# A fused cross-attention and MoE-style FFN: the first tile in float32, split weights from the second on

**Trace summary.** One profiled execution on the slowest core, in us unless ns is written; L12 is line 12 of the kernel. 1 busy time (PEld: TensorE's weight loads), 2 busy tenths in 40 slices (PEclk: granted clock), 3 DMA queues, 4 the chain that ended last, 5 costly groups with the idle time before them and its releaser, 6 DMA issues.

```text
span 632.8 us, 7958 instructions
## 1 busy us (share of the span) xinstructions
PE 538.8 (85%) x2637; PEld 252.7 (40%) x2637; DVE 395.9 (63%) x1133; ACT 240.7 (38%) x340; POOL 199.6 (32%) x242
## 2 busy tenths in 40 slices
PE   1306636599989999999999999999999999999993
PEld 0103213244444444444454444444444444444441
DVE  6946576477867747685857476767565656563311
ACT  5366537544334333334344342342524242423110
POOL 3301021303835131654441413563514141411110
PEclk9999657699999999999999999999999999999997
DMA  8512530211211232021212311111212121111101
GB/s 284 181 67 66 167 133 0 83 26 35 50 34 34 50 97 55 25 60 25 51 34 50 101 42 42 40 44 26 59 25 60 26 58 26 41 26 35 25 18 41
DMA packets 61753, 37.10 MB, mean 59 GB/s; under 512 B 49168, under 2 KB 49680, under 8 KB 61712
## 3 DMA queue, kind: packets, MB, share of 16 engines
q1 hardware_dynamic: 61712, 36.59, 21.4%
HBM read 20.72 MB, written 4.19 MB: 39 GB/s over the span
## 4 chain that ended last, share of the span: by engine, by line
PE 72%; DVE 11%; ACT 8%; issue 6%; POOL 1%; DMA 1%; SPq 0%; POOLq 0%; DVEq 0%; ACTq 0%
PE gate L906 30%; PE up L906 27%; PE even L936 10%; DVE x L1136 3%; PE odd L888 2%; ACT gate_up_hi L600 2%; ACT gate_up_hi L613 2%; DVE gate_up_lo L1303 1%; ACT L659 1%; DVE ctx_m L1058 1%; PE even L860 1%; PE odd L860 1%; DMA ctx_in<-in_ctx 1%; ACT L663 1%; PE turn L826 1%
## 5 line engine op out<-in xcount | busy, mean ns | idle before, releaser
L675 ACT ACTIVATE silu<-gate,w_back 128x512 f32<-128x512 f32 x80 | 55.0, 688 | 194.9 <-PE gate L906 194.7
L906 PE MATMUL gate<-gate_up_hi,zT_hi 128*128 128x512 f16 x320 | 124.9, 390 | 0.0
L906 PE MATMUL gate<-gate_up_lo,zT_hi 128*128 128x512 f16 x320 | 124.7, 390 | 0.0
L906 PE MATMUL gate<-gate_up_hi,zT_lo 128*128 128x512 f16 x320 | 124.2, 388 | 0.0
L906 PE MATMUL up<-gate_up_hi,zT_hi 128*128 128x512 f16 x320 | 121.3, 379 | 0.0
L906 PE MATMUL up<-gate_up_lo,zT_hi 128*128 128x512 f16 x320 | 121.3, 379 | 0.0
L906 PE MATMUL up<-gate_up_hi,zT_lo 128*128 128x512 f16 x320 | 121.3, 379 | 0.0
L1232 DVE SCALAR_TENSOR_TENSOR part<-up,coef,silu 128x256 f32<-128x256 f32 x128 | 55.9, 478 | 54.2 <-PE up L906 53.9
L547 POOL TENSOR_TENSOR hid<-hid,part 128x256 f32<-128x256 f32 x48 | 34.8, 725 | 162.9 <-DVE part L1232 162.7
L531 POOL TENSOR_TENSOR gain<-var,minus_half 128x1 f32<-128x1 f32 x16 | 11.3, 703 | 138.9 <-DVE neg_mean L1150 138.9
L906 PEld LDWEIGHTS gate<-gate_up_hi,zT_lo 128*128 128x128 f16 x320 | 32.0, 100 | 40.1 <-issue 4.1
(11 more groups left out here) (156 smaller groups left out, 824.8 us busy)
## 6 DMA issues: line engine op xcount, KB each, us to landing
ctx_in<-in_ctx SPq DMA_DIRECT2D x16, 256.0 KB, 3.7
...
stage<-in_L_ffn_w_up SPq DMA_DIRECT2D x3, 1024.0 KB, 5.1
stage<-in_L_ffn_w_gate SPq DMA_DIRECT2D x2, 1024.0 KB, 8.2
ctx_in<-in_L_ffn_w_gate SPq DMA_DIRECT2D x2, 1024.0 KB, 5.1
stage<-in_L_ffn_shared_w_gate SPq DMA_DIRECT2D x1, 1024.0 KB, 7.5
stage<-in_L_ffn_shared_w_up SPq DMA_DIRECT2D x1, 1024.0 KB, 9.8
```

What stands on the lines that cost most here:

```text
L675: nc.scalar.activation(silu[:, k % 2, :], gate_ps[k % 2][:], ACT.Silu, scale=w_back[:, n:n + 1]).then_inc(silu_done, 1)
L906: mm = nc.tensor.matmul(ps[:], zT[a][:, t % 2, kc, :], wgu[w][:, n - 1 + i, kc, :], start=(m == 0), stop=(m == 3 * KC - 1))
```

**Old kernel.**

| | us |
|---|---|
| median of 3 runs | 636.28 (633.89 to 636.39) |
| the profiled execution | 634.54 |
| its span, first to last instruction | 632.8 |
| PE busy | 538.8 (85%) |
| DVE busy | 395.9 (63%) |
| ACT busy | 240.7 (38%) |
| POOL busy | 199.6 (32%) |

**Reference program.**

```python
# quantisation to fp8 grids: x in blocks of 1x128, ctx in blocks of 128x128
x = x + einsum('emk,enk->emn', quant(layernorm(x)), quant(ctx))
xt = layernorm(x)                                  # (2048, 512)
probs = softmax(xt @ w_router)                     # 128 experts
topk_p, topk_idx = top_k(probs, 4)
topk_w = topk_p / (sum(topk_p) + EPS)
basis = silu(xt @ w_gate).reshape(T, 8, 256) * (xt @ w_up).reshape(T, 8, 256)
p = amplitudes[..., 0]**2 + amplitudes[..., 1]**2
mix = p / (sum(p) + EPS)                           # (128, 8)
mixed = einsum('tek,tki->tei', mix[topk_idx], basis)
out = sum over e of (mixed @ w_down) * topk_w * expert_scale[topk_idx]
out += (silu(xt @ shared_w_gate) * (xt @ shared_w_up)) @ shared_w_down
x = x + out
```

**Patch.** Tile 0 is computed from float32 operands. z of tile 0 is made only as `y2` in float32, transposed in float32 (`turn_z32`), kept in `z32T` (in the room of one of the two output tiles), and multiplied with the weights as they landed in their staging slots (`route32`, `pair32`): four float32 matmuls for each 512 x 512 block instead of twelve float16 ones. Tile 0's scales become constants. Tiles 1 to 15 use the split weights as before, and tile 1 is now the one that waits for them (`wait_ready` in `pair` and `route` for t = 1).

A staging slot may be loaded anew only when its chunk has been split and tile 0 has used it (`wait_first_tile`). There are seven slots: two new ones (`LENT`) lie in the room of the split chunks 9 and 10, which therefore wait for chunks 5 and 6. Both halves of a chunk lie side by side in one tensor `wgu` for that. The groups are chunks 0 to 2, then pairs of chunks. The high halves of chunks 4, 6 and 8 are made by POOL (`ON_POOL`, a `split_w` on POOL with a `tensor_scalar`) instead of ACT. The down chunk is split before 9 and 10, and 9, 10 and the low half of the down chunk are split inside tile 1's lists. Flips and spreads of the groups stand between the matmuls of `pair32`. The layer norm's chain on DVE has four steps, and `z_lo` counts a semaphore of its own.

```diff
@@ -90,10 +90,13 @@
     CHUNKS = 2 + 2 * (PAIRS + 1)
     DOWN = CHUNKS - 1
-    GROUPS = [(0, 1)] + [(n, min(n + 2, CHUNKS)) for n in range(1, CHUNKS, 2)]
+    GROUPS = [(0, 3)] + [(n, min(n + 2, CHUNKS)) for n in range(3, CHUNKS, 2)]
     assert IS == CW and D == CW and E == P and NB == 4 and KPC == 2 and KC == 4
-    SLOT = {1: 0, 2: 1, 3: 2, 4: 3, 5: 4, 6: 0, 7: 1, 8: 2, 9: 4, 10: 0, DOWN: 3}
+    SLOT = {1: 0, 2: 1, 3: 2, 4: 3, 5: 5, 6: 6, 7: 4, 8: 0, 9: 1, 10: 2, DOWN: 3}
+    ORDER = list(range(9)) + [DOWN, 9, 10]
+    LENT = {9: 5, 10: 6}
+    ON_POOL = (4, 6, 8)
...
-        wgu = [sb(f"gate_up_{h}", [P, 2 * (PAIRS + 1), KC, CW], F16) for h in ("hi", "lo")]
+        wgu = sb("gate_up", [P, 2 * (PAIRS + 1), 2, KC, CW], F16)
...
+        for n in LENT:
+            stage.append(wgu[:, n - 1].rearrange("p h c w -> p (h c w)").bitcast(F32))
...
+        z32T = y_out[:, 0].rearrange("p (c n) -> p c n", c=KC)
...
+        def wait_first_tile(eng, n):
+
+
+            p = (n - 1) // 2 - 1
+            eng.wait_ge((gate_full, up_full)[(n - 1) % 2], use(0, p) + 1)
...
                 if slot_before(n):
                     wait_ready(sp, slot_before(n))
+                    wait_first_tile(sp, slot_before(n))
...
-            load_chunk(3)
-            load_chunk(4)
-            load_chunk(5)
+            for n in (3, 4, 5, 6):
+                load_chunk(n)
             load_x(2)
-            for n in (6, 7, 8, DOWN, 9, 10):
+            for n in (7, 8, 9, 10, DOWN):
                 load_chunk(n)
-            wait_ready(sp, 9)
+            wait_ready(sp, 7)
+            wait_first_tile(sp, 7)
...
+            def split_w(n):
+                wait_scale(pool, n)
+                nc.gpsimd.tensor_scalar(w_part(0, n), w_staged(n), w_scale[:, n:n + 1], None, ALU.mult
+                                        ).then_inc(w_hi_pool, 1)
...
-            for t in range(TILES):
+            rstd_of(2)
+            split_w(4)
+            rstd2_of(1)
+            split_w(6)
+            mix_parts(0, 0)
+            round_x(2)
+            mix_parts(0, 1)
+            split_w(8)
+            mix_parts(0, 2)
+
+            for t in range(1, TILES):
                 b = t // NB
                 front, ahead = t + 1 < TILES, t + 2 < TILES
                 early, late = ctx_turns(t)
-                if t >= 1:
-                    mix_parts(t - 1, 3)
+                mix_parts(t - 1, 3)
...
+                if n in LENT:
+                    wait_ready(act, LENT[n])
+                    wait_first_tile(act, LENT[n])
...
-                wait_at(act, ln_step, LN_STEPS * t)
+                if t == 1:
+                    act.wait_ge(turned0, turn_of(HI, "z", 0) + 1)
+                elif t > 1:
+                    act.wait_ge(z_lo_done, t - 1)
                 nc.scalar.activation(y2[:], x2[:, t % 3, :], ACT.Identity, bias=shift2[:], scale=gain2[:]
                                      ).then_inc(y2_done, 1)
-                if t >= 1:
+                if t == 0:
+                    return
+                if t >= 2:
                     wait_z_turned(act, t - 1, HI)
                 nc.scalar.activation(z[0][:], x2[:, t % 3, :], ACT.Identity, bias=shift2[:], scale=gain2[:]
                                      ).then_inc(z_hi_done, 1)
+
+            def keep_z32():
+                act.wait_ge(turned0, turn_of(HI, "z", 0) + 1)
+                nc.scalar.copy(z32T.rearrange("p c n -> p (c n)"), turn_ps[0][:]).then_inc(kept0, 1)
...
             norm1(0)
+            scale_ctx(2)
             sum_w(0)
-            scale_ctx(2)
+            sum_w(1)
+            sum_w(2)
+            keep_ctx(0)
             scale_ctx(3)
-            sum_w(1)
-            for c in range(2):
-                keep_ctx(c)
+            sum_w(3)
+            keep_ctx(1)
+            keep_ctx(2)
             keep_x(0)
-            for c in range(2, NB):
-                keep_ctx(c)
+            keep_ctx(3)
             split_w(0)
-            sum_w(2)
             split_w(1)
-            split_w(2)
             norm1(1)
-            sum_w(3)
             sum_w(4)
             norm2(0)
-            keep_z(0)
+            split_w(2)
+            keep_z32()
+            sum_w(5)
+            sum_w(6)
+            silus(0, -1)
+            keep_x(1)
+            exps(0)
             split_w(3)
-            split_w(4)
-            exps(0)
-            sum_w(5)
-            silus(0, -1)
+            sum_w(7)
+            keep_weight(0)
             abs_shared(0)
-            sum_w(6)
-            keep_weight(0)
-            keep_x(1)
             split_w(5)
+            sum_w(8)
             silus(0, 0)
-            split_w(6)
-            sum_w(7)
-            sum_w(8)
+            norm1(2)
             norm2(1)
             split_w(7)
+            keep_z(1)
             silus(0, 1)
-            split_w(8)
             sum_w(9)
-            keep_z(1)
+            silus(0, 2)
             sum_w(10)
-            norm1(2)
-            split_w(9)
-            silus(0, 2)
-            split_w(10)
+            sum_w(DOWN)
             exps(1)
-            sum_w(DOWN)
+            keep_weight(1)
             silus(0, 3)
             split_w(DOWN)
-            keep_weight(1)
             for t in range(1, TILES):
                 front, ahead = t + 1 < TILES, t + 2 < TILES
@@ -744,7 +779,11 @@
                     keep_x(2)
                 silus(t, -1)
                 h_hi(t - 1)
+                if t == 1:
+                    split_w(9)
                 silus(t, 0)
+                if t == 1:
+                    split_w(10)
...
+            def turn_z32():
+                pe.wait_ge(y2_done, 1)
+                bank_free(HI, "z", 0)
+                for kc in range(KC):
+                    mm = nc.tensor.transpose(turn_ps[0][:, kc * P:(kc + 1) * P], y2[:, kc * P:(kc + 1) * P], ident32[:])
+                mm.then_inc(turned0, 1)
+
+            def route32():
+                pe.wait_ge(kept0, turn_of(HI, "z", 0) + 1)
+                wait_staged(pe, 0)
+                pe.wait_ge(att_step, ATT_STEPS)
+                for kc in range(KC):
+                    mm = nc.tensor.matmul(odd_ps[:, 0:E], z32T[:, kc, :], y_out[:, 1, kc * E:(kc + 1) * E],
+                                          start=(kc == 0), stop=(kc == KC - 1))
+                mm.then_inc(logit_full, 1)
+
+            def pair32(p, between={}):
+
+
+                k, n = use(0, p), chunk(p)
+                for i, (ps, full) in enumerate(((gate_ps[k % 2], gate_full), (up_ps[k % 2], up_full))):
+                    for kc in range(KC):
+                        if KC * i + kc in between:
+                            between[KC * i + kc]()
+                        if kc == 0:
+                            pe.wait_ge(kept0, turn_of(HI, "z", 0) + 1)
+                            wait_staged(pe, n + i)
+                            wait_at(pe, (silu_done, up_read)[i], k - 1)
+                        mm = nc.tensor.matmul(ps[:], z32T[:, kc, :], w_staged(n + i)[:, kc * CW:(kc + 1) * CW],
+                                              start=(kc == 0), stop=(kc == KC - 1))
+                    mm.then_inc(full, 1)
...
             turn_ctx(0)
+            flip_w(0)
+            spread_w(0)
             turn_ctx(1)
+            turn_ctx(2)
             turn_x(0)
-            turn_ctx(2)
-            flip_w(0)
             turn_ctx(3)
-            spread_w(0)
             for kc in range(KC):
                 attend(0, kc)
-            flip_w(1)
-            spread_w(1)
-            flip_w(2)
-            spread_w(2)
-            turn_z(0, HI)
-            turn_z(0, LO)
-            route(0)
-            pair(0, -1)
-            turn_weight(0)
-            coefs(0)
-            turn_x(1)
-            flip_w(3)
-            spread_w(3)
-            pair(0, 0, {4: lambda: attend(1, 0), 5: lambda: attend(1, 1), 6: lambda: attend(1, 2)})
-            attend(1, 3)
-            flip_w(4)
-            spread_w(4)
-            pair(0, 1)
-            turn_z(1, HI)
-            turn_z(1, LO)
-            flip_w(5)
+            turn_z32()
+            route32()
+            pair32(-1, {1: lambda: flip_w(1), 4: lambda: spread_w(1), 6: lambda: [turn_x(1), attend(1, 0)]})
+            pair32(0, {2: lambda: [attend(1, 1), flip_w(2)], 4: lambda: spread_w(2), 5: lambda: attend(1, 2),
+                       7: lambda: [turn_weight(0), attend(1, 3)]})
+            pair32(1, {2: lambda: coefs(0), 5: lambda: flip_w(3), 7: lambda: spread_w(3)})
+            pair32(2, {5: lambda: [turn_z(1, HI), turn_z(1, LO)]})
+            pair32(3, {0: lambda: route(1), 1: lambda: flip_w(4), 4: lambda: spread_w(4), 5: lambda: flip_w(5)})
             spread_w(5)
-            route(1)
-            pair(0, 2)
-            flip_w(6)
-            spread_w(6)
             turn_weight(1)
-            pair(0, 3)
...
             scale_ctx(0)
+            scale_ctx(1)
             mask_ctx(0)
-            scale_ctx(1)
             mask_ctx(1)
```

(98 more changed lines are left out.)

58 lines of the change are left out of this document (26 added, 32 removed).

**Estimate beforehand.** TensorE was taken to bound tiles 1 to 15, waits on weight preparation the head. Tile 0's 52.8 us put `coefs(1)` at 92; with tile 1 at 39, `coefs(2)` came 32 us earlier: 634.5 - 32 = 602.5, said 603, range 590 to 622.

**After the run.** The kernel now needs 3.7% less time.

The changed kernel takes 611.9 us (median of 4 runs, 611.48 to 612.36) where the kernel before takes 635.83 us in the same comparison: a ratio of 0.963, interval 0.961 to 0.965. That is 23.9 us less; forecast were 603 us, some 33 less. The sign and most of the mechanism held.

| | before | forecast | after |
|---|---|---|---|
| `route32` starts (us) | – | 39.1 | 38.28 |
| `coefs(1)`, end of tile 0 | 129.99 | 92 | 98.24 |
| `coefs(2)`, end of tile 1 | 162.89 | 131 | 139.97 |
| tile 1 alone | 32.9 | 39 | 41.7 |
| tile 2 alone | 36.4 | 36.4 | 36.2 |

What follows compares the result with a forecast made beforehand.

Steps and rivals of the forecast that it cites:

- the transpose: PE's float32 transpose of 128 columns, 0.11 us against 0.055 in 16-bit, taken to price a float32 matmul at 0.86 us.
- cheap float32: Rival: float32 matmuls in tile 0 at 0.43 us each, `coefs(1)` near 86, 597 us; chance 0.06.
- low clock: Rival: float32 matmuls in tile 0 don't raise the clock, about 5 us gained, 629 us; chance 0.07.
- slower: Rival: low clock and both weight loads exposed, 2.37 us per float32 matmul in tile 0, 656 us; chance 0.05.
- (a): Tile 0, pair -1: `attend(1,0)` directly follows `turn_x(1)` and waits for `keep_x(1)`, 0.7 us.
- (b): Tile 0: `spread_w(2)` waits for DVE's `lane_w(2)`, queued behind `pick(0)`, which POOL's `split_w(4)` holds off, 2.2 us.
- (c): Tile 0: `turn_z(1)` waits for `z_lo(1)`, behind `lo_w(5)`, 0.4 us.
- (d): Tile 0: `flip_w(4)` waits for `sum_w(10)`, held by `lo_w(6)` and `silus(0,2)`, 1.9 us.
- (e): Tile 0: `flip_w(5)` needs `scales_w(4)`, behind `lo_w(7)` and `largest(1)`, 1.6 us.
- (f): End of tile 0: `pick(1)` behind `scales_w(5)`, then `turn_weight(1)`, `keep_weight(1)`, `coefs(1)`, 2 us.
- half on the path: Tile 0: at 5.0 us a split, POOL's three add 3 x 2.0 = 6 us, half of it reckoned on the path.
- heavy POOL: Rival: POOL's splits take 5 us or more, more of it on the path, 3 to 8 us dearer, 609 us; chance 0.07.

Runs made afterwards that it cites:

- run 1: Changed kernel with the high halves of chunks 4, 6 and 8 made by ACT instead of POOL: 602.84 us, ratio 0.948.
- run 2: Changed kernel with POOL's three splits over 512 of 2048 columns each, the rest left unmade: 599.84 us.
- Run 8: Changed kernel with TensorE given extra 256-column matmuls in the four places where it waits longest: 608.73 us, ratio 0.957.
- Run 4: Changed kernel with DVE's low halves of DOWN, 9 and 10 not computed, ACT writing scaled copies in their place: 606.17 us.

**Why the prediction was right and where it was off.**

- **The bound.** Right, though one row was misread: the low stretch of the earlier trace rows ends at 127 us (its four low digits are slices five to eight, of 15.8 us each) and not at 142. No pair of tile 0 waits for a split any more; run 1, without POOL's splits, has the forecast's gain. The range held because it allowed 8 us for the waits of tile 0, which ended 6.2 us late.
- **Start and price of a float32 matmul.** Right: 38.28 for 39.1, and two records of 0.43 us, so the transpose was the row to go by, not the 16-bit pace. The rivals that hung on it (cheap float32, low clock, slower) fell with it.
- **POOL's split.** The mis-sized term: 3 us was taken, 5.45 is measured, above even the upper end of 5.0. That end was four times a two-input pass of 1.26 us, and a one-input pass of 512 columns takes 1.56 us (run 2): one operand less did not make it cheaper here. The Trainium skill's GPSIMD Engine Reference (Engine selection) has one-input instructions at roughly line rate, which gave the prediction's estimate of 1.7 us. These rows contradict it: 5.45 us for 2048 columns.
- **Whom POOL holds.** That POOL holds DVE was right, which steps it holds was not. The prediction had the second split delay `lo_w(4)` and the third `lo_w(8)`, steps that PE does not wait for in tile 0. Held were `lane_diag` and `up_back`, with one tensor operand and two columns, and these stand in or ahead of the lane chains that PE waits for; `lo_w(4)` took its usual 2.33 us. The Trainium skill's SBUF — State Buffer (SBUF: two separate sides) says that the loser waits for the whole instruction. The trace agrees for these two (65.70 + 3.62 ends with POOL's step), but `weight` ended 1.6 us before POOL's step did.
- **Waits of tile 0.** 8.8 us were forecast, 13.0 came. (a) 0.91 for 0.7, (b) 1.79 for 2.2, (c) none for 0.4, (d) 1.49 for 1.9 and (e) 1.75 for 1.6 are good. Missed were 2.98 us before `spread_w(3)`, behind the second split, and 2.1 of the 4.1 us of (f), behind the third (2.90 + 0.77 + 0.45). Of a split's time beyond 3 us "half on the path" was reckoned; by the straight line of run 2 it is 6.4 of 7.4 us, with the low clock that the waits bring included.
- **The clock.** One rise was charged with 2 us, and full speed was expected from 43 us on. That one came (`route32` and the first records up to 41.97), and so did three more, 3.1, 2.3 and 1.7 us. None of the three was in the sum. Run 8 shows that 4.7 us of these 7.1 were on the path up to `coefs(2)`.
- **Loads.** Right: no wait of tile 0 or 1 ends with a transfer of weights.
- **Tile 1.** 41.7 for 39. Its waits were forecast where they came (`attend(2,3)`, `down(0)`, `flip_ctx(1)`) but are smaller, 4.7 us for 7.6; in run 1, whose tile 1 starts at full clock, they are 6.9. Run 4 shows that DVE's three low halves make them. PE was busy 37.0 us for the 31.8 forecast: 4.0 by the low clock, and the other 1.2 by an own work reckoned too small: no row gives 31.8, and tile 1 of before had 32.7.
- **Tile 2.** 36.2 for 36.4, with some luck. Tiles 1 to 15 were all called bound by TensorE, but tile 2 of before has 3.2 us in which PE is idle. Its wait of 2.00 us is followed by the low clock in four of the eight runs of the changed kernel and its variants, and tile 2 then takes 37.9 to 38.1 us.
- **The sum.** Tile 0 6.2 us late (+4.2 waits, +3.1 clock, -0.8 start), tile 1 2.7, tile 2 0.2 early. What happened is mostly the rival *heavy POOL*, and beside it the three further falls of the clock, which no rival priced. *Heavy POOL* was given 609 us and a chance of 0.07: with a split bounded at 2 and 5 and nothing of its size in the trace, 3 was no better founded than 5.
